# A gated-memory stage computed in 64x64 matmul tiles, with its gate lines made tile by tile

## The edit

Scores and mixing are cut by sequence and by half of the contraction into 64x64 tiles, so the block matrices and their zeroing go. The context tile is loaded as it is, with one DMA instead of two. Weighing is one instruction over 128 partitions, reading two banks. The lines are read in place, as 32 rows, with no copies by ScalarE, and are made for one tile at a time, three tiles ahead, with two banks for them in place of four; the scores take the four banks that the lines had. The spread lines get a second buffer.

```diff
--- before.py
+++ after.py
@@ -469,24 +469,24 @@
 
     with Stage(nc, "memory") as st:
         cover, eye_bf = st.sb("cover", [P, P], BF16), st.sb("eye_bf", [P, S], BF16)
-        qx, ctxT = st.two("qx", [P, 2, 4, S]), [st.sb(f"ctxT{j}", [P, 2, P]) for j in range(4)]
-        line_k = [st.sb(f"line_k_{part}", [P, 4, P], F32R) for part in ("hi", "lo")]
-        spread_q = [st.sb(f"spread_q_{part}", [P, H, S], F32R) for part in ("hi", "lo")]
-        ctx_in, zeroed = [st.sem(f"ctx_in{j}") for j in range(4)], st.sem("zeroed")
+        qx, ctxT = st.two("qx", [P, 2, 4, S]), [st.sb(f"ctxT{j}", [P, P]) for j in range(4)]
+        spread_q = [[st.sb(f"spread_q{j}_{part}", [P, H, S], F32R) for part in ("hi", "lo")] for j in range(2)]
+        ctx_in = [st.sem(f"ctx_in{j}") for j in range(4)]
         decay = [st.sb(f"decay{j}", [P, CH]) for j in range(4)]
-        cT = st.two("cT", [P, H, 2, S])
+        cT = st.two("cT", [P, H, S])
         sq = st.two("sq", [P, H, W])
         ssq, sums = st.sb("ssq", [P, NT, H]), st.sb("sums", [P, NT, H])
         den, root, error = (st.sb(n, [P, 4 * H]) for n in ("den", "root", "error"))
         seen, ready = st.sem("seen"), st.sem("ready")
-        (spread, scored, exped, weighed, mixed, kept, reduced) = (
-            st.counter(n, BEFORE) for n in ("spread", "scored", "exped", "weighed", "mixed", "kept", "reduced"))
-        (lined, picked, z_made, absed, floored, powered, var_made, capped, logged, rooted, squared, erred, refined, scaled,
+        (spread, z_made, scored, exped, weighed, mixed, kept, reduced) = (
+            st.counter(n, BEFORE) for n in ("spread", "z_made", "scored", "exped", "weighed", "mixed", "kept", "reduced"))
+        lined = st.sem("lined")
+        (absed, floored, powered, var_made, capped, logged, rooted, squared, erred, refined, scaled,
          weighted, added) = (
-            st.counter(n) for n in ("lined", "picked", "z_made", "absed", "floored", "powered", "var_made", "capped", "logged",
+            st.counter(n) for n in ("absed", "floored", "powered", "var_made", "capped", "logged",
                                     "rooted", "squared", "erred", "refined", "scaled", "weighted", "added"))
-        z = [m.A_all[:, j * CH:j * CH + CH] for j in range(4)]
-        s_bank = [m.B[0][:, j * CH:j * CH + CH] for j in range(2)]
+        z = [m.B[0][:, j * CH:j * CH + CH] for j in range(2)]
+        s_banks = m.A_all[:].rearrange("p (n c) -> p n c", n=4)
         out_bank = [m.B[1][:, j * CH:j * CH + CH] for j in range(2)]
         out = [m.B[1][:, j * CH:j * CH + H * (W + 1)].rearrange("p (h w) -> p h w", h=H) for j in range(2)]
         quad = lambda x, it: x[:, bass.ds(it * 4, 4), :]
@@ -497,14 +497,11 @@
             def _(sp):
                 def load_ctx(it, j):
                     sp.wait_ge(scored, done(it, j, 4))
-                    for r in range(2):
-                        rows = slice(r * S, r * S + S)
-                        sp.dma_start(ctxT[j][rows, r], d["ctxT"][rows, it * 4 + j]).then_inc(ctx_in[j], 16)
+                    sp.dma_start(ctxT[j][:], d["ctxT"][:, it * 4 + j]).then_inc(ctx_in[j], 16)
 
                 def step(it, j):
                     at4(it, j, 4, load_ctx)
 
-                sp.wait_ge(zeroed, 6)
                 steps4(step, after=2)
                 m.early.load_l0f_middle(sp, d)
 
@@ -519,9 +516,10 @@
                                        m.head4[:, None, :, None].broadcast_to([P, 2, 4, S]), ALU.mult).then_inc(spread, 1)
 
                 def line(it, j):
-                    pool.wait_ge(z_made, past(it))
-                    pool.sem_inc(seen, 1)
-                    for spread_part, part in zip(spread_q, m.lines_q):
+                    if it >= 2:
+                        pool.wait_ge(z_made, done(it - 2, 3))
+                        pool.sem_inc(seen, 1)
+                    for spread_part, part in zip(spread_q[it % 2], m.lines_q):
                         last = pool.tensor_tensor(spread_part[:], repeat_heads(part[:, it * S:it * S + S].bitcast(F32), H),
                                                   spread_heads(m.head_row[:], S), ALU.mult)
                     last.then_inc(lined, 1)
@@ -537,9 +535,11 @@
                     pool.tensor_tensor(u, u, repeat_heads(m.norm_w[:], 4), ALU.mult).then_inc(weighted, 1)
 
                 def step(it, j):
+                    if it == -1 and j == 0:
+                        line(0, 0)
                     at4(it, j, 2, spread_x)
-                    if j == 0:
-                        at4(it, j, 4, line)
+                    if j == 1:
+                        at4(it, j, 7, line)
                     if j == 3:
                         at4(it, j, -4, apply)
 
@@ -551,12 +551,11 @@
                     dve.wait_ge(scored, done(it, j))
                     dve.wait_ge(exped, done(it, j))
                     dve.wait_ge(mixed, done(it, j, 2))
-                    by_head = lambda x: x.rearrange("p (h q) -> p h q", h=H)
-                    for b in range(2):
-                        r = slice(b * S, b * S + S)
-                        last = dve.tensor_tensor(cT[j % 2][r, :, b], by_head(s_bank[j % 2][r]), by_head(decay[j][r]),
-                                                 ALU.mult)
-                    last.then_inc(weighed, 1)
+                    in_half = lambda x: x.rearrange("p (r c) -> p r c", r=2)
+                    first = j % 2 * 2
+                    dve.tensor_tensor(in_half(cT[j % 2][:].rearrange("p h q -> p (h q)")),
+                                      s_banks[:, first:first + 2, 0:4 * S], in_half(decay[j][:]), ALU.mult)\
+                       .then_inc(weighed, 1)
 
                 def reduce(it, j):
                     dve.wait_ge(kept, done(it, j))
@@ -596,14 +595,6 @@
                     for t in range(4):
                         dve.bn_stats(m.S6[:, it * 4 + t, :], m.X[:, it * 4 + t, :])
 
-                for tile in ctxT:
-                    dve.memset(tile[:], 0.0).then_inc(zeroed, 1)
-                dve.wait_ge(zeroed, 1)
-                zeros = ctxT[0][:].rearrange("p r k -> p (r k)")[:, None, :].broadcast_to([P, 2, 2 * P])
-                for tile in line_k:
-                    dve.tensor_copy(tile[:].rearrange("p (n g) k -> p n (g k)", n=2), zeros).then_inc(zeroed, 1)
-                for tile in cT:
-                    dve.memset(tile[:], 0.0)
                 dve.memset(cover[:], 0.0).then_inc(ready, 1)
                 dve.tensor_copy(eye_bf[:], m.eye64[:])
                 dve.wait_ge(ready, 1)
@@ -629,9 +620,9 @@
             @block.scalar
             def _(act):
                 def exps(it, j):
-                    act.wait_ge(z_made, past(it + 1))
+                    act.wait_ge(z_made, done(it, j))
                     act.wait_ge(weighed, done(it, j, 4))
-                    act.activation(decay[j][:], z[j], ACT.Exp).then_inc(exped, 1)
+                    act.activation(decay[j][:], z[j % 2], ACT.Exp).then_inc(exped, 1)
 
                 def keep(it, j):
                     t = it * 4 + j
@@ -641,14 +632,6 @@
                     act.copy(sums[:, t, :], out[j % 2][:, :, W])
                     act.copy(m.xnT[:, t, :].rearrange("p (h w) -> p h w", h=H), out[j % 2][:, :, 0:W]).then_inc(kept, 1)
 
-                def pick(it, j):
-                    act.wait_ge(z_made, past(it))
-                    for g in range(4):
-                        r = slice(g * 32, g * 32 + 32)
-                        for line_part, part in zip(line_k, m.lines_k):
-                            last = act.copy(line_part[r, g], part[r, it * P:it * P + P].bitcast(F32))
-                    last.then_inc(picked, 1)
-
                 def invert(it, j):
                     act.wait_ge(capped, past(it + 1))
                     act.wait_ge(scaled, past(it))
@@ -657,12 +640,9 @@
                     act.activation(root[:], root[:], ACT.Exp, scale=-0.5).then_inc(rooted, 1)
 
                 act.preload_act_table_set("natural_log_exp_and_others")
-                act.wait_ge(zeroed, 6)
 
                 def step(it, j):
                     at4(it, j, 2, exps)
-                    if j == 0:
-                        at4(it, j, 4, pick)
                     at4(it, j, -1, keep)
                     if j == 2:
                         at4(it, j, -4, invert)
@@ -672,28 +652,27 @@
             @block.tensor
             def _(pe):
                 def lines(it, j):
-                    pe.wait_ge(exped, done(it, 3, 4))
-                    for g in range(4):
-                        pe.matmul(z[g], cover[:], repeat_heads(eye_bf[:], H), start=True, stop=False)
-                    pe.wait_ge(lined, past(it + 1))
-                    pe.wait_ge(picked, past(it + 1))
+                    pe.wait_ge(exped, done(it, j, 2))
+                    pe.matmul(z[j % 2], cover[:], repeat_heads(eye_bf[:], H), start=True, stop=False)
+                    pe.wait_ge(lined, it + 1)
                     pe.sem_inc(seen, 1)
```

(26 more changed lines are left out.)

## The computation

```python
gate_in = jnp.concatenate([q, k, v], axis=-1)             # k = v = ctx, q = layernorm(x)
ig = jnp.transpose(gate_in @ igate_w.T + igate_b, (0, 2, 1))
fg = jnp.transpose(gate_in @ fgate_w.T + fgate_b, (0, 2, 1))
log_f_cum = jnp.cumsum(jax.nn.log_sigmoid(fg), axis=-1)
log_fg_mat = log_f_cum[:, :, :, None] - log_f_cum[:, :, None, :]
log_D = jnp.where(ltr, log_fg_mat + ig[:, :, None, :], -jnp.inf)
max_log_D = jnp.max(log_D, axis=-1, keepdims=True)
D = jnp.exp(log_D - max_log_D)
qk = jnp.einsum('bhsd,bhtd->bhst', qh, kh) / jnp.sqrt(jnp.float32(dh))
C = qk * D
normalizer = jnp.maximum(jnp.abs(jnp.sum(C, axis=-1, keepdims=True)), jnp.exp(-max_log_D))
h = jnp.einsum('bhst,bhtd->bhsd', C / (normalizer + EPS_BACKEND), vh)
# then h is normalized per head, scaled by norm_w and tanh(g_xattn[0]), and added to x
```

## Where the time went without the edit

| what | us |
|---|---|
| median of the timed runs | 1836.4 |
| the profiled execution, its own time | 1841.79 |
| its span on core 4, the slowest | 1840.0 |
| memory stage: first matmul to the end of the last | 116.62 to 366.92 |
| first instruction of the stage on VectorE (clearing of ctxT) | 110.83 |
| TensorE matmuls busy, of the 242 us from 124 to 366 | 241.46 |
| VectorE busy in the same stretch | 166.59 |
| GpSimd busy in the same stretch | 131.51 |
| ScalarE busy in the same stretch | 97.50 |

### Its profile

One profiled execution on the slowest core, in us unless ns is written; L12 is line 12 of the kernel. 1 busy time (PEld: TensorE's weight loads), 2 busy tenths in 40 slices (PEclk: granted clock), 3 DMA queues, 4 the chain that ended last, 5 costly groups with the idle time before them and its releaser, 6 DMA issues. The chain is left out here.

```text
span 1840.0 us, 33020 instructions; the slowest of 8 cores (1821.9 to 1840.0 us)
## 1 busy us (share of the span) xinstructions
PE 1515.4 (82%) x12311; PEld 1157.9 (63%) x12311; DVE 1073.3 (58%) x2223; ACT 863.9 (47%) x1716; POOL 680.5 (37%) x669
## 2 busy tenths in 40 slices
PE   2559999969999999999799999979880469385685
PEld 0237777758888888888577777758660355154363
DVE  6955677751233123302488888869589665474373
ACT  1223444354454345435377777722786342253261
POOL 1324555552643144214133333264451210083271
PEclk9668899989999999999799999989985689688897
DMA  6300000100000000000000000000103130100000
GB/s 181 118 12 16 18 18 20 66 21 1 0 1 1 1 1 1 0 1 1 12 18 17 17 17 17 11 1 0 69 35 103 41 110 1 40 4 13 12 2 23
DMA packets 49393, 47.90 MB, mean 26 GB/s; under 512 B 18470, under 2 KB 41812, under 8 KB 47956
## 3 DMA queue, kind: packets, MB, share of 16 engines
q1 hardware_dynamic: 47508, 41.19, 7.6%
q10 hardware_dynamic: 1728, 4.60, 0.8%
HBM read 38.44 MB, written 5.24 MB: 24 GB/s over the span
## 5 line engine op out<-in xcount | busy, mean ns | idle before, releaser
L990 DVE TENSOR_TENSOR early_w<-A,early_s 128x512 f32<-128x512 f32 x16 | 11.1, 691 | 327.6 <-PE A L896 327.6
L820 POOL TENSOR_TENSOR l0f_hid_lo<-l0f_value,l0f_hid_hi 128x512 fp32r<-128x512 f32 x64 | 85.3, 1343 | 208.9 <-ACT l0f_hid_hi L937 206.1
L705 PEld LDWEIGHTS B<-vd,memory_cT 128*128 128x128 f32 x1024 | 126.4, 202 | 26.6 <-issue 26.6
L1385 POOL TENSOR_TENSOR l1x_kx<-l1x_kT,l1x_head_of 128x512 f32<-128x512 f32 x64 | 66.6, 1040 | 195.9 <-ACT l1x_kT L1513 195.9
L705 PE MATMUL B<-vd,memory_cT 128*128 128x68 f32 x1024 | 135.5, 289 | 0.5 <-DVE memory_cT L557 0.5
L557 DVE TENSOR_TENSOR memory_cT<-B,memory_decay 64x512 f32<-64x512 f32 x128 | 88.2, 689 | 73.1 <-PE B L695 64.9
L825 POOL TENSOR_TENSOR l0f_mid_lo<-l0f_value,l0f_mid_hi 128x512 fp32r<-128x512 f32 x64 | 82.7, 1293 | 78.0 <-ACT l0f_mid_hi L944 78.0
L517 POOL TENSOR_TENSOR memory_qx<-xnT,head 128x512 f32<-128x512 f32 x64 | 67.0, 1047 | 91.0 <-PE B L695 90.7
L1423 DVE TENSOR_REDUCE l1x_top<-A 128x16 f32<-128x1024 f32 x64 | 78.4, 1224 | 24.7 <-PE A L1569 24.6
L1428 DVE TENSOR_TENSOR l1x_prob<-A,l1x_top 128x1024 f32<-128x1024 f32 x64 | 77.8, 1215 | 0.1
L1503 ACT COPY l1x_pT<-B 128x1024 f32<-128x1024 f32 x64 | 64.8, 1012 | 26.6 <-PE B L1585 26.5
(11 more groups left out here) (513 smaller groups left out, 4491.5 us busy)
## 6 DMA issues: line engine op xcount, KB each, us to landing
l1f_spill<-l1f_work SPq DMA_DIRECT2D x6, 768.0 KB, 3.3
X<-in_x SPq DMA_DIRECT2D x4, 1024.0 KB, 15.8
gates_ctxT<-in_ctxT ACTq DMA_DIRECT2D x4, 1024.0 KB, 6.4
gates_rows<-in_ctx_rows SPq DMA_DIRECT2D x16, 256.0 KB, 3.7
memory_ctxT<-in_ctxT SPq DMA_DIRECT2D x128, 32.0 KB, 2.1
l1x_ctxT<-in_ctxT SPq DMA_DIRECT2D x64, 64.0 KB
l1f_after_x<-l1f_spill SPq DMA_DIRECT2D x4, 768.0 KB, 6.9
early_h<-in_l0f_h SPq DMA_DIRECT2D x2, 1024.0 KB, 7.3
```

The lines of the kernel that those rows point to most:

```text
L705: last = pe.matmul(out_bank[j % 2][:, h * (W + 1):(h + MIX_WINDOW) * (W + 1)], cT[j % 2][:, h].rearrange("p b q -> p (b q)"), m.vd_flat[:, ...
L820: pool.tensor_tensor(hid[j][LO][:, o], value[j][:, o], plain(hid[j][HI][:, o]), ALU.subtract)\
```

## Timing with the edit

Change in run time: -2.7%.

The changed kernel takes 1783.88 us (median of 4 runs, 1782.73 to 1787.09), against 1835.77 us for the kernel before, run beside it: ratio 0.9726, 95% interval 0.9707 to 0.9744, so 2.7% or 52 us faster. In the profiled execution the slowest core's span fell from 1840.0 us (core 4) to 1782.2 us (core 5).

What follows compares the result with a forecast made beforehand. TensorE was taken to bound the memory stage: sixteen times 14.5 - 10.5 us gives 64 us, the clock about 9 and dropped clearing and line copies about 4, in all 77 us: 1760 us, range 1735 to 1800.

Steps and rivals of the forecast that it cites:

- Main cause of the gain: Memory stage: TensorE bounds it between first and last matmul; small tiles on their own array parts cut 14.5 us per four tiles.
- the two matmul terms: TensorE, per tile: scores about 0.45 us instead of some 0.95, mixing 1.25 us instead of 2.0.
- The lines: TensorE's gate lines in the memory stage: three passes a tile kept, so still 2.7 us per four tiles.
- The waits: Memory stage: TensorE's 9.5 us and GpSimd's 8.9 us per four tiles nearly tie; waits between them make it 10.5 us.
- The clock and the slowest core: Memory stage: granted clock 0.81 up to 200 us makes TensorE's seconds cost more; about 9 us more saved.
- The way to lose: Mixing: 64-row tiles do not overlap, records keep 125 ns, 4 us a tile; about 1930 us; slower by over 1% 0.03.
- The dropped clearing: Ahead of the memory stage's first matmul: dropping the clearing and the line copies gives about 4 us.

## Looking back

### Why the forecast of 1760 us was right in kind and 24 us too low

The forecast was a gain of 77 us, 1760 us in a range of 1735 to 1800; the gain was 52, at 1783.88 us.

**Main cause of the gain: right.** TensorE bounded the stage (busy 50.00 of 50 us on every core before), and small matmuls on separate parts of the array take it less time: the 32 mixing matmuls of a tile last 0.22 us each and are through in 1.06 us. Scores and mixing fell from 2.95 to 1.54 us a tile, and the stage from 228.4 us, on the six cores whose clock was undisturbed before, to between 174.2 and 176.6. Taken in steps: the mixing alone brings the stage to about 205 us (kernel 1807.56), lines by tile with the second buffer and the rest to about 192 (1796.79), the scores with the single load to about 175 (1783.88).

**Size of the two matmul terms: nearly right.** Scores were forecast at 0.45 us instead of 0.95 and took 0.48; mixing was forecast at 1.25 instead of 2.0, from rows of 128x64 tiles, and took 1.06. By starts the two took 1.01 and 1.94 before, with the same sum of 2.95.

**The lines: the step that failed.** The forecast kept them at 2.7 us per four tiles because the number of passes is the same. They take 4 x 0.98 = 3.9; measured alike, from the first cover matmul to the scores, four tiles took 2.92 us before. The number of passes is the same, but each tile now goes from cover to line passes to scores by three steps of 0.31 to 0.34 us, where equal passes follow each other at 0.23; before, steps of 0.28 to 0.31 us stood there once in four tiles. Putting the wait for GpSimd ahead of the cover changed nothing (ratio 0.9737 against 0.9726), so it is not that wait. TensorE's own work is thus 4 x 2.52 = 10.1 us a round, not 9.5.

**The waits: right in size, wrong in cause.** The forecast added 1.0 us a round because GpSimd's 8.9 us and TensorE's 9.5 nearly tied. The wait is 1.24 us, but it is VectorE's order: three normalizer instructions run beside GpSimd's spreading, take 0.92 to 0.97 us instead of 0.19, and the weighing that the mixing needs stands behind them. With three of the five normalizer instructions moved behind the next weighing the round fell to 10.15 and 10.51 us, the stage by some 13 us and the kernel to 0.9935 of the changed one (1769.0 us), with GpSimd doing the same work faster. That the wait came out near the forecast's 1.0 us is luck. In all a round takes 11.3 us, not 10.5; on the six cores with an undisturbed clock the stage fell by 52 to 54 us where 64 were forecast.

**The clock and the slowest core: read from one core.** The forecast took 9 us from a granted clock of 0.81 up to 200 us, seen on core 4. Only cores 4 and 5 had it, where it lengthened the stage by 13.6 to 14.1 us, and the metric is the slowest of eight. From start to the next stage's first instruction core 4 did gain 70.8 us (379.1 to 308.3), near what was forecast; the six cores that had been at 1.00 gained 50 to 58. Then another core was last: core 5 reached that point 5 us after core 4, and lost 6 us more in a later stage, untouched by the change, from the third layer's first attention transpose to the fourth's first mixing (1398.4 to 1526.9 us, 128.5; core 4 before: 1463.9 to 1586.2, 122.3). There its clock was lower, as on the other cores of its die (126 to 129 us on cores 4 to 7; 122 to 126 on cores 0 to 3). First the kernel after, core 5, then the kernel before, core 4, both some 71 us into that stretch:

```profile
1470.00:1490.00 20.00, 20.00 (x81) 12.37 (x81) 12.07 (x35) 3.92 (x7) 0.00 (x0) 0.86 0.00 1
```

```profile
1535.00:1555.00 20.00, 20.00 (x96) 12.83 (x95) 12.92 (x39) 4.78 (x8) 0.00 (x0) 1.00 0.00 1
```

So the profiled gain is 57.8 us of core 4's 70.8. The timed gain is 52, since the profiled run of the kernel before, at 1841.79 us, lay 6 us above its median. Of the 25 us between the gains of 77 and 52, 6 are thus core 4's own, 13 the change of the slowest core and 6 the choice of the profiled run. Part of the 52 is the clock of the kernel before in these runs: in later runs it took 1829.49 and 1830.83 us, against 1835.77 here. That the clock differs among the cores from run to run is seen; why a given core gets less is not settled.

**The way to lose: did not come.** The forecast's rival, 64-row tiles that do not overlap, would have kept 125 ns a mixing record; 32 records take 1.06 us, 33 ns each.

**The dropped clearing: gained, and mostly lost again.** The forecast took 4 us for work dropped ahead of the first matmul. On the mean of the eight cores the first matmul of the stage came 3.5 us earlier (115.2 to 111.7 us), but the first mixing only 0.6 us earlier (122.7 to 122.1). Between the two the kernel before took 6.8 to 8.0 us, the changed one 10.4 on every core: the lines of five tiles now go there, tile by tile, and the clock is at the 1.2 GHz level all that time. The forecast had no term for this start.

### What to carry to other kernels

Count the passes and also the steps from one kind of matmul to the next: here each step from covers to line passes to scores took TensorE about 0.1 us more than a step between equal passes, and going through them in every tile instead of once in four ate about 1 us a round of the 5.6 that the smaller tiles gave. When the bounding engine gets faster, look for what stands ahead of its feeder in that engine's order: a weighing behind a few short instructions that GpSimd held up cost 1.24 us in a round of four tiles, and moving most of them behind it took some 13 us off the stage. Where the metric is the slowest of several cores, read the stage and its clock on every core before pricing it from one.

### What was not expected of the hardware

With the 128x128 mixing put back beside 64x64 scores and 32-row lines (1995.31 us) TensorE was busy without a gap from 130 to 510 us, and its clock stayed at the 1.2 GHz level (0.50) on all eight cores. The changed kernel, which differs from it in the mixing and weighing, also began the stage at 0.50, as busy, and went to 2.4 GHz by about 131 us on core 5. With the old lines and scores and 64x64 mixing the clock was at 1.00 from 120 to 250 us (core 7). So putting the mixing back took the stage from some 175 to 389 us, through the clock and the wider tiles together; what made the clock stay is open. With GpSimd's spreading of the lines put one tile later, the clock fell back to 0.50 once or twice in the stage on every core: the wait was gone in every other round, and the kernel still took 0.9722 of the one before, as the changed one with 0.9726.

VectorE instructions of 0.19 us on 32 elements took 0.92 to 0.97 us when a GpSimd instruction was running, a one-input one as well (L578, 0.96 us with the spreading moved).
